# Gated layer with row masks: the mask multiplied into the unturned products, the two rest slabs folded into one, search rounds respaced

## What was changed

The gate's and the up projection's rest slabs become one slab of 384 columns (tiles 20 to 23), whose tiles each come by two DMAs. The search begins at tile 25, its first 11 rounds 1.8 tiles apart and the rest 2.17 apart, and ends at tile 85. ScalarE squares the signs of each half of the tokens (0 for a tie, else 1) and sums them. VectorE scans 1 minus that square into PSUM to rank the ties, in two pieces for each half of the tokens, compares, and multiplies the 0/1 result into `prods` before they are turned. `cover`, `cover_group` and the second, bfloat16 identity go; the six turns move from the chunk stage to tiles 105, 106, 112, 115, 118 and 121. The list of low halves that VectorE makes changes. The last two output pieces are multiplied in PSUM and not in SBUF. The hand-over of the turned products to ScalarE and VectorE is as before, with the bank of `turn_bank(g)`.

```diff
-A_TILES = NS * SLAB_TILES + REST_TILES
+A_TILES = NS * SLAB_TILES
+FOLDED = 2 * REST_TILES
+KF = KR // 2
 B_TILES = 2 * (NJ - 1) + 1
-AU0 = A_TILES
+AR0 = A_TILES
+AU0 = AR0 + FOLDED
 B0 = AU0 + A_TILES
 BD0 = B0 + B_TILES
 AD0 = BD0 + NJ
...
-TURN_BANK = 6
-COVER_BANKS = (0, 1, 2)
-ZERO_BANK = 3
-ROUND_SLOT = [A_TILES + 1 + (11 * n) // 5 for n in range(ROUNDS)]
-MASK_SLOT = ROUND_SLOT[-1] + 1
+FAST = 11
+ROUND_SLOT = [AU0 + 1 + (9 * n) // 5 if n < FAST else AU0 + 20 + (13 * (n - FAST)) // 6 for n in range(ROUNDS)]
+CHECK_SLOT = ROUND_SLOT[-1] + 1
+MASK_SLOT = BD0 + 3
...
-LO_DVE = tuple(range(3, 22, 2)) + tuple(range(25, 91, 5)) + (94, 97) + tuple(range(101, 131, 2))
+LO_DVE = tuple(range(3, 24, 2)) + tuple(range(30, 90, 10)) + tuple(range(107, 131, 2))
...
-TURN_SLOT = [48, 55, 62, 69, 76, 82]
-COVER_SLOT = [AD0 - LAST] * 3 + [AD0 + 3, AD0 + 5, AD0 + 9]
+assert CHECK_SLOT < MASK_SLOT < AD0 and BD0 + 2 < MASK_SLOT
+TURN_SLOT = [AD0 - LAST - 1, AD0 - LAST] + [AD0 + LAST + 3 * g for g in range(TURNS - 2)]
...
+def turn_bank(g):
+    return 2 if g == 1 else 0
 def slab_end(g):
-    half, s = divmod(g, SLABS)
-    return half * A_TILES + (SLAB_TILES * (s + 1) if s < NS else A_TILES)
+    return SLAB_TILES * (g + 1) if g < NS else AU0 + SLAB_TILES * (g - NS)
...
-        ranks = [at(f"ranks{t}", [I], I16, key_at + t * I * 4) for t in range(NT)]
-        keep = [at(f"keep{t}", [NJ * P], BF16, key_at + t * I * 4) for t in range(NT)]
+        nontie = [at(f"nontie{t}", [I], BF16, key_at + t * I * 4) for t in range(NT)]
...
+        ranks = ps[:, KEEP_BANKS, :].rearrange("p b n -> p (b n)")
...
+                if AR0 <= m < AU0:
+                    tile, half = divmod(m - AR0, 2)
+                    cols = slice(half * KF * REST, (half + 1) * KF * REST)
+                    sp.dma_start(w_raw[q][:, 0:KF * REST], w_ag_rest[tile][:, cols]).then_inc(landed[q], 16)
+                    sp.dma_start(w_raw[q][:, KF * REST:2 * KF * REST], w_au_rest[tile][:, cols]).then_inc(landed[q], 16)
+                else:
+                    sp.dma_start(w_raw[q][:, :], source(m)).then_inc(landed[q], 16)
...
-                if 4 <= g < 4 + SLABS:
+                first = slab_end(g) - SLAB_TILES
+                if 4 <= g < 4 + SLABS - 1:
                     pe.wait_ge(a_silu, g - 3)
-                elif g >= 4 + SLABS:
-                    pe.wait_ge(a_prod, g - 3 - SLABS)
...
+                    pe.wait_ge(a_prod, g - 4 - NS + 1)
                 for m in range(first, slab_end(g)):
                     q = m % RING
                     weights(m)
-                    for j in range(chunks):
-                        k = (m - first) * chunks + j
-                        cols = slice(j * wide, (j + 1) * wide)
+                    for j in range(KW):
+                        k = (m - first) * KW + j
+                        if g == NS:
+                            high, low = (w[q][:, 0:2 * KF * REST].rearrange("p (h k n) -> p k h n", h=2, k=KF)[:, j, :, :] for w in (w_hi, w_lo))
+                        else:
+                            high, low = w_hi[q][:, j * BANK:(j + 1) * BANK], w_lo[q][:, j * BANK:(j + 1) * BANK]
                         for t in range(NT):
-                            bank = ps[:, 2 * (g % 4) + t, 0:wide]
+                            bank = ps[:, 2 * (g % 4) + t, :]
+                            if g == NS:
+                                bank = bank[:, 0:2 * REST].rearrange("p (h n) -> p h n", h=2)
                             x_hi, x_lo = x_part(0, k, t), x_part(1, k, t)
-                            pe.matmul(bank, x_hi, w_hi[q][:, cols], start=(k == 0), stop=False)
-                            pe.matmul(bank, x_hi, w_lo[q][:, cols], start=False, stop=False)
-                            ins = pe.matmul(bank, x_lo, w_hi[q][:, cols], start=False, stop=(k == KC - 1))
+                            pe.matmul(bank, x_hi, high, start=(k == 0), stop=False)
+                            pe.matmul(bank, x_hi, low, start=False, stop=False)
+                            ins = pe.matmul(bank, x_lo, high, start=False, stop=(k == KC - 1))
                     ins.then_inc(tiles_done, 1)
             first_slab()
-            for g in range(1, 2 * SLABS):
+            for g in range(1, 2 * SLABS - 1):
                 a_slab(g)
...
             def turn(g):
-                pe.wait_ge(a_prod, SLABS)
-                if g > 0:
-                    pe.wait_ge(hid_a_split, g)
+                if g == 0:
+                    pe.wait_ge(masked, 2 * NT)
+                if g >= 2:
+                    pe.wait_ge(hid_a_split, g if g > 2 else 1)
                 c = slab_chunks(g)
                 for n in range(c.stop - c.start):
                     for t in range(NT):
                         at_col = n % 2 * TB + t * P
-                        ins = pe.transpose(ps[:, TURN_BANK + n // 2, at_col:at_col + P], prods[:, c.start + n, t, :], ident[:, :])
+                        ins = pe.transpose(ps[:, turn_bank(g) + n // 2, at_col:at_col + P], prods[:, c.start + n, t, :], ident[:, :])
                 ins.then_inc(turned, 1)
...
             pe.wait_ge(hid_b_ready, PARTS - 3)
-            pe.wait_ge(hid_a_split, TURNS)
             for c in range(NJ - LAST):
+                if BD0 + c in TURN_SLOT:
+                    turn(TURN_SLOT.index(BD0 + c))
                 weights(BD0 + c)
                 pe.wait_ge(hid_b_ready, part_of(c) + 1)
                 for piece in B_PIECES:
                     ins = down(BD0 + c, c, piece, hid_b_hi, hid_b_lo)
                 ins.then_inc(tiles_done, 1)
-            for g in range(TURNS):
-                if COVER_SLOT[g] < AD0:
-                    cover(g)
+            turn(TURN_SLOT.index(AD0 - LAST))
             for c in range(NJ - LAST, NJ):
                 weights(BD0 + c)
...
-                        pe.wait_ge(hid_a_ready, c // SLAB_TILES + 1)
+                        pe.wait_ge(hid_a_split, c // SLAB_TILES + 1)
+                    if t == NT - 1 and c == 0:
+                        pe.wait_ge(hid_a_split, 2)
                     for piece in OUT_PIECES[2 * t:2 + 3 * t]:
                         ins = down(AD0 + c, c, piece, hid_a_hi, hid_a_lo)
                     if t == NT - 1:
                         ins.then_inc(tiles_done, 1)
             for c in range(LAST, NJ - LAST):
-                if AD0 + c in COVER_SLOT:
-                    cover(COVER_SLOT.index(AD0 + c))
+                if AD0 + c in TURN_SLOT:
+                    turn(TURN_SLOT.index(AD0 + c))
                 weights(AD0 + c)
-                pe.wait_ge(hid_a_ready, c // SLAB_TILES + 1)
+                pe.wait_ge(hid_a_split, c // SLAB_TILES + 1)
                 for piece in OUT_PIECES:
...
+            def nonties_of(t, n):
+                act.wait_ge(signed, n + 1)
+                act.activation(nontie[t][:, :], signs[t][:, :], ACT.Square, accum_out=nontie_sum[:, t:t + 1]).then_inc(nonties, 1)
...
-                dve.wait_ge(tiles_done, slab_end(SLABS + s))
+                g = SLABS + s if s < NS else NS
+                b0 = 2 * (g % 4)
+                dve.wait_ge(tiles_done, slab_end(g))
...
-            def zero_of_scan():
+            def one_of_scan():
                 dve.wait_ge(hid_b_ready, PARTS)
-                dve.memset(zero, 0.0).then_inc(zeroed, 1)
...
+                dve.memset(one, 1.0).then_inc(one_set, 1)
+            def mask_need(t, n):
+                dve.wait_ge(one_set, 1)
+                dve.wait_ge(nonties, n + 1)
+                dve.tensor_scalar(need[:, t:t + 1], sign_sum[:, t:t + 1], nontie_sum[:, t:t + 1], -0.5, ALU.add, ALU.mult).then_inc(tie_step, 1)
+            def mask_half(t, n, half):
+                c = slice(0, NJ // 2) if half == 0 else slice(NJ // 2, NJ - 1)
+                low, high = c.start * P, c.stop * P if half == 0 else I
+                wide = high - low
+                done = 1 + 7 * n + 3 * half
+                dve.wait_ge(tie_step, done)
+                if 2 * n + half > 0:
+                    dve.wait_ge(masked, 2 * n + half)
+                start = -K_ZERO if half == 0 else carry[:, t:t + 1]
+                dve.tensor_tensor_scan(ranks[:, 0:wide], one.to_broadcast([P, wide]), nontie[t][:, low:high], start, ALU.add, ALU.subtract).then_inc(tie_step, 1)
+                dve.wait_ge(tie_step, done + 1)
+                dve.tensor_copy(carry[:, t:t + 1], ranks[:, wide - 1:wide]).then_inc(tie_step, 1)
+                dve.wait_ge(tie_step, done + 2)
+                dve.scalar_tensor_tensor(out=ranks[:, 0:wide], in0=ranks[:, 0:wide], scalar=need[:, t:t + 1], in1=signs[t][:, low:high],
+                                         op0=ALU.is_gt, op1=ALU.is_gt).then_inc(tie_step, 1)
+                dve.wait_ge(tie_step, done + 3)
+                whole = (c.stop - c.start) * P
+                ins = dve.tensor_tensor(prods[:, c, t, :], ranks[:, 0:whole].rearrange("p (c f) -> p c f", f=P), prods[:, c, t, :], ALU.mult)
+                if half == 1:
```

(164 more changed lines are left out.)

## What the kernel has to compute

```python
x = L0_attn_x; xn = _layernorm(x)            # 2048 tokens x H 1024
# branch A, I = 2752 features
s = silu(xn @ w_gate.T)
_, idx = top_k(-abs(s), I // 2)              # of each token the half with the smallest |s|,
s[rows, idx] = 0.0                           # ties taken in order of index
s = (s * (xn @ w_up.T)) @ w_down.T
# branch B, its own weights
g = silu((silu(xn @ W_gate.T) * (xn @ W_up.T)) @ W_down.T)
out = x + s * g
```

## The kernel as it stood

| of the profiled execution | value |
|---|---|
| its own time | 398.98 us |
| span of the slowest core (cores 396.6 to 397.2) | 397.2 us |
| TensorE busy | 382.7 us, 96% |
| TensorE weight loads busy | 339.4 us, 85% |
| VectorE busy | 280.9 us, 71% |
| ScalarE busy | 246.2 us, 62% |
| GpSimd busy | 230.2 us, 58% |
| chain that ended last | TensorE 81%, VectorE 12%, DMA 2%, ScalarE 2% |

### One profiled run, no edit

One profiled execution on the slowest core, in us unless ns is written; L12 is line 12 of the kernel. 1 busy time (PEld: TensorE's weight loads), 2 busy tenths in 40 slices (PEclk: granted clock), 3 DMA queues, 4 the chain that ended last, 5 costly groups with the idle time before them and its releaser, 6 DMA issues.

```text
span 397.2 us, 5706 instructions; the slowest of 8 cores (396.6 to 397.2 us)
## 1 busy us (share of the span) xinstructions
PE 382.7 (96%) x2321; PEld 339.4 (85%) x2321; DVE 280.9 (71%) x399; ACT 246.2 (62%) x249; POOL 230.2 (58%) x101
## 2 busy tenths in 40 slices
PE   6899999999999999999999999999949999999995
PEld 6688888988888999999999999988838878888884
DVE  4889341379799887969997997999999545435204
ACT  3494434588687759978869988898731434443400
POOL 1778447487866855757755748745770543454323
PEclk9699999999999999999999999999988999999999
DMA  7966555565655655656555656665533645665502
GB/s 204 318 196 215 179 183 175 199 200 178 204 147 198 202 176 165 202 164 194 174 167 178 187 170 202 164 208 180 191 106 107 201 169 160 209 182 191 160 0 106
DMA packets 20186, 70.62 MB, mean 178 GB/s; under 512 B 2240, under 2 KB 2496, under 8 KB 20160
## 3 DMA queue, kind: packets, MB, share of 16 engines
q1 hardware_dynamic: 20160, 70.26, 56.3%
HBM read 69.21 MB, written 1.05 MB: 177 GB/s over the span
## 4 chain that ended last, share of the span: by engine, by line
PE 81%; DVE 12%; DMA 2%; ACT 2%; issue 2%; SPq 1%; DVEq 0%
PE ps L410 9%; PE ps L409 9%; PE ps L408 9%; PE ps L424 9%; PE ps L425 9%; PE ps L426 9%; PE ps L479 8%; PE ps L480 8%; PE ps L481 8%; DVE below L825 3%; DMA w_raw<-w_ag 2%; PE ps L350 2%; DVE ranks L863 1%; DVE w_lo L745 1%; PE ps L438 1%
## 5 line engine op out<-in xcount | busy, mean ns | idle before, releaser
L681 POOL TENSOR_TENSOR w_lo<-w_raw,w_hi 128x1024 fp32r<-128x1024 f32 (+1 forms) x90 | 225.2, 2517 | 152.4 <-ACT w_hi L551 152.4
L551 ACT ACTIVATE w_hi<-w_raw 128x1024 fp32r<-128x1024 f32 (+1 forms) x131 | 135.3, 1049 | 83.3 <-DMA w_raw<-wd_a 35.0
L424 PE MATMUL ps<-xnT,w_hi 128*128 128x256 f32 x344 | 97.0, 282 | 0.0
L426 PE MATMUL ps<-xnT,w_lo 128*128 128x256 f32 x344 | 96.5, 281 | 0.0
L425 PE MATMUL ps<-xnT,w_hi 128*128 128x256 f32 x344 | 96.5, 280 | 0.0
L825 DVE TENSOR_SCALAR_CACHE_REDUCE below<-keys,cand 128x2752 uint8<-128x2752 f32 x31 | 95.2, 3070 | 0.0
L745 DVE TENSOR_TENSOR w_lo<-w_raw,w_hi 128x1024 fp32r<-128x1024 f32 (+1 forms) x41 | 71.5, 1762 | 14.8 <-ACT w_hi L551 14.7
L605 ACT ACTIVATE signs<-keys,cand 128x2752 bf16<-128x2752 f32 x31 | 80.0, 2580 | 0.5 <-DVE cand L836 0.5
L410 PE MATMUL ps<-w_hi,xnT 128*128 128x512 f32 (+1 forms) x176 | 65.5, 372 | 0.0
L426 PEld LDWEIGHTS ps<-xnT,w_lo 128*128 128x128 f32 x344 | 65.3, 190 | 0.0
L409 PE MATMUL ps<-w_lo,xnT 128*128 128x512 f32 (+1 forms) x176 | 65.2, 371 | 0.0
(11 more groups left out here) (108 smaller groups left out, 386.8 us busy)
## 6 DMA issues: line engine op xcount, KB each, us to landing
w_raw<-w_b SPq DMA_DIRECT2D x43, 512.0 KB, 3.5
w_raw<-wd_b SPq DMA_DIRECT2D x22, 512.0 KB, 3.5
w_raw<-wd_a SPq DMA_DIRECT2D x22, 512.0 KB, 4.6
w_raw<-w_ag SPq DMA_DIRECT2D x20, 512.0 KB, 3.7
w_raw<-w_au SPq DMA_DIRECT2D x20, 512.0 KB, 3.4
x_res<-x SPq DMA_DIRECT2D x4, 256.0 KB, 5.9
w_raw<-w_ag_rest SPq DMA_DIRECT2D x2, 384.0 KB, 3.1
w_raw<-w_au_rest SPq DMA_DIRECT2D x2, 384.0 KB, 3.1
```

The source lines that it names most:

```text
L424: pe.matmul(dst, hi, xnT[:, 0, k, :], start=(k == 0), stop=False)
L426: ins = pe.matmul(dst, lo, xnT[:, 0, k, :], start=False, stop=(k == KC - 1))
L551: act.activation(w_hi[q][:, 0:w], w_raw[q][:, 0:w], ACT.Copy).then_inc(hi_act, 1)
L681: pool.tensor_tensor(w_lo[q][:, 0:w], w_raw[q][:, 0:w], w_hi[q][:, 0:w].bitcast(F32), ALU.subtract).then_inc(lo_pool, 1)
```

## Timing with the edit

Run time went down by 3.2%.

The median of the four runs of the kernel after is 388.12 us. One of them, of 436.6 us, had one die at a granted clock of 0.81 to 0.84 and is left out in what follows: the other three have a median of 387.55 us (386.05 to 388.7) against 400.28 us before, a ratio of 0.968 with a 95% interval of 0.964 to 0.973. Expected were 387.2 us, 385.2 to 391.5. The profiled execution took 388.7 us.

What follows compares the result with a forecast made beforehand. TensorE was taken to bound the slab, chunk and down stages, 96% busy over the span. The terms gave 400.1 - 8.0 - 2.5 - 2.5 = 387.1 us; predicted were 387.2 us, from 385.2 to 391.5.

Steps and rivals of the forecast that it cites:

- The hold and the half-clock steps go, 8.0 us: Mask stage: TensorE's 5.4 us wait for VectorE's low half and 2.6 us of half-clock matmul steps disappear, 8.0 us together.
- the one tile that was seen waiting: Mask stage: TensorE waits 5.4 us for one weight tile's low half, behind VectorE's rank and keep operations.
- expected were 25: VectorE's mask work: starts near tile 93, needs some 25 us and leaves nothing else waiting.
- GpSimd holds the pace, but closely: GpSimd makes every low half of 26 tiles at 2.52 us each, against 2.76 us of TensorE per tile.
- The strongest way to a slower kernel: VectorE's masking slows GpSimd's 26 low halves to about 3.4 us, 17 us in holds; near 404 us, slower overall 0.02.
- The fold gives 2.5 us: Rest slabs: 96 matmuls of 192 columns, 10.7 us, become 48 of 384 columns, 8.2 us; 2.5 us off.
- The covers give 2.5 us: TensorE no longer turns the mask: all 44 covers, at 0.056 us each, take 2.5 us off.
- The 44 turns of the products: TensorE's product turns stay 44, only later; no gain or loss in the sum.

## Afterwards

### Why the prediction was right

Expected were 387.2 us with a range of 385.2 to 391.5; the kernel takes 387.55 us against 400.28, a ratio of 0.968 (0.964 to 0.973), or 12.7 us less.

The main cause is the list of the weight tiles whose low half VectorE makes. Before, VectorE had to make tile 97's after its first masking steps, and TensorE stood idle for 5.4 us and then stepped every 0.43 us instead of 0.23 for 5.9 us. With the low halves of tiles 94, 97, 101, 103 and 105 given to GpSimd in the kernel before, and nothing else changed, it took 390.97 us, a ratio of 0.978: 8.8 us less, where the whole change gives 12.7. With only 94 and 97 put back on VectorE in the kernel after, a hold of 4.4 us and the half clock returned and it took 392.9 us.

Step by step:

- "The hold and the half-clock steps go, 8.0 us": right. With the list alone the down-B stage (the first down projection, in which the hold lay) fell from a median of 69.0 us over the eight cores (68.7 to 69.5) to 61.0 on each of them, 8.0 us. Of the clock the trace shows a granted clock of 0.51 in the 6 us behind the idle time, which is the 1.2 GHz level, with 0.43 us a step, and 1.00 from then on, the 2.4 GHz level, with 0.23. The Trainium skill, "TensorE: Matmul & The Clock Gate", section "Wait — 56ns, not 53.3ns?", gives 426.7 ns for 512 columns at 1.2 GHz, and the trace agrees; it gives 215.7 ns at 2.4 GHz, and here the measurement decides: 12 matmuls take 2.74 us, 0.229 each.
- The prediction laid the hold to the one tile that was seen waiting. The change did what was needed, as VectorE makes no low half of tiles 81 to 106 any more, but as an account that was too narrow. The masking is 27 us of VectorE work (expected were 25) that no low half which TensorE needs soon may stand behind: with tiles 94 and 97 alone moved off it, tile 101 was held for 9.4 us and the kernel took 402.6 us.
- The respacing of the search had no term in the sum, and it has none: with the rounds spread again until tile 89 the kernel after took 386.9 us, and with the respacing as its only change the kernel before took 401.1 us, a ratio of 1.001 (0.999 to 1.003), with new holds of 3.9 and 1.7 us on its slowest core.
- "GpSimd holds the pace, but closely", at 2.52 us a tile: it holds the pace, and less closely than that. In the kernel after it makes eight low halves in a row in 19.0 us, 2.38 each against TensorE's 2.74. With the old mask steps, and the low halves among them moved to GpSimd, it needed 2.70 each, and VectorE's last mask operation, with two SBUF inputs, took 3.74 us beside it, against 1.59 where GpSimd stood idle. In the new mask steps at most one tensor operand lies in SBUF, the other in PSUM. The Trainium skill, "GPSIMD Engine Reference", section "1. Specifications", has the SBUF interfaces shared between GpSimd and VectorE, with contention from VectorE instructions with two SBUF inputs; the two rates agree with it. The strongest way to a slower kernel, GpSimd's low halves slowed to 3.4 us by the masking, did not occur.
- "The fold gives 2.5 us" (the two rest slabs of 192 columns as one of 384): right in its stage, which fell from 109.6 to 107.2 us. With the folded slab issued as twice as many matmuls of 192 columns from the same tiles, the stage took 109.6 us again.
- "The covers give 2.5 us" (TensorE no longer turns the mask): the stages agree. The chunk, down-B and down-A stages together took 252.8 us with the list alone and 249.8 after, 3.0 us less for the covers and all else that changed in them. The 44 turns of the products cost some 4.3 us in the chunk stage before, and that stage fell by 4.4; they came back in the down stages, as the prediction had it, in place of the covers. No run took the covers out alone.
- No term of the sum is off by more than some 0.5 us, and the total is 0.4 us above the forecast, less than the 2.7 us by which the runs of the kernel after differ. What the sum has no term for is the scatter of the head. In the profiled execution the slowest core's head took 29.9 us in place of 26.5, with a 5.0 us wait for the turned activations; the other seven cores' slab stages began at 25.2 to 27.3 us. The change has no visible share in that: three more kernels with the changed program up to there began their slab stages at 25.6 to 27.6 us on all 24 cores, against 26.0 to 26.6 before. That the total came so near is in part luck, as one such head moves it by 3 us.

### What to carry to other kernels

An engine that works through a program in order holds a consumer by whatever stands ahead of the consumer's item: before moving work, list every item behind the long block, not only the one that was seen waiting. Removing the first hold alone can make the next one longer. When the bottleneck engine idles, add the steps at its lower clock to the price: here they were 2.6 us on 5.4. And check the helper that inherits the work against the consumer's pace (2.70 us a tile against 2.74), with the contention of the stage it will run in.

### What the runs showed of the hardware that was not expected

In the chunk stage TensorE steps at one of two rates that last, differently on cores of the same run with the same program and a full granted clock. The first and last starts on core 1 and core 2 of the kernel after with the search late:

```profile
L440 PE MATMUL ps<-xnT,w_lo x344: 276/276/280, 134.5 to 251.2; 128*128 128x256 f32 x172
```

```profile
L440 PE MATMUL ps<-xnT,w_lo x344: 281/281/282, 133.8 to 255.0; 128*128 128x256 f32 x172
```

116.7 against 121.2 us for the same 1,032 matmuls, 0.113 against 0.118 us each, with no wait in the stage on either. Seven of eight cores of the kernel after were at 121.2 us, and six of eight at 116.7 with the search late. With the rest slab in two four were at 116.7 and four at 118.5, the latter at 0.113 us a step for the first four fifths of the stage and at 0.118 in the last. Before the change all eight cores took 125.5 us in this stage, which without the turns is 0.118 us a step. So the stage can take 4.5 us more or less on one and the same program.

What picks the rate stays open. One thing goes with it: in the three kernels with the folded slab as in the change (24 cores), the slab stage ahead took 107.3 us or more on eight cores, because TensorE had waited somewhere in it for a moment, and all eight went on at the faster rate for most of the chunk stage or all of it; on the other sixteen it took 107.2, and fifteen went on at the slower. That the short wait brings the faster rate is not shown, and it is not the only way there, as the cores of the kernel with the rest slab in two began at the faster rate without one. Nor is it shown that an edit picks the rate: each kernel was traced in one execution, and core 7 of the kernel with the search late spans 378.7 to 385.4 us in its six executions. The faster chunk stage is one reason why the kernel with the rest slab in two was not slower in total, and totals that differ by 2 us were judged here by their stages.
